# Routed experts on one core: 34 row tiles instead of 36, the mixed tiles cut into four 32-row quarters

### What does this kernel compute?

```python
scores = jax.nn.softmax(xf @ w_router, axis=-1)
expert_weights, expert_indices = jax.lax.top_k(scores, TOP_K)
cw = cw.at[jnp.arange(T)[:, None], expert_indices].add(expert_weights)
h = jax.nn.silu(jnp.einsum('td,edh->teh', xf, w1)) * jnp.einsum('td,edh->teh', xf, w3)
y = jnp.einsum('teh,ehd->ted', h, w2)
moe_out = jnp.einsum('te,ted->td', cw, y)
shared = jax.nn.silu(xf @ ws1) * (xf @ ws3) @ ws2
out = shared / (TOP_K + 1) + moe_out * (TOP_K / (TOP_K + 1))
```

### What does the change do?

The mixed tiles are cut into four quarters of 32 rows (`PART`, `PARTS`), each with an expert of its own. Fewer rows are lost to padding, and 34 slots always suffice: 18 of pairs, 7 whole and 9 mixed. The lead has 8 tiles (`MIXED0` = 1, only tile 4 is mixed); the rounds stay 8.

- The quarters' `w1` and `w3`: the first from the resident copies, the second by DMA as before (`part_weights`), the third copied by ACT and the fourth by DVE from the resident copies (`up_copy`, two copies of 128x1024 each, into `late` and into the space of `x_rows`). The quarters' `w2`: three ACT copies of 128x1024 (`down_copy`) instead of one.
- `quarters_mm` issues four matmuls with 32 columns each where `parts` issued two with 64.
- The scatter of a mixed tile splits by choice: the first add takes the rows that are their token's first expert, the second the others; each has 128 rows, and the rows that aren't its own go to the spare rows (`by_choice`). DVE works out both index columns (`meta_of(..., mixed=True)`, four small operations more).
- DVE's first `yo` of the first pair waits for the adds of all 8 lead tiles (before: of the first 8 of 10).

```diff
-HALF_T = P // 2
-SLOTS = ((2 * B * S + NE * (HALF_T - 1)) // HALF_T + 1) // 2
+PART = 32
+PARTS = P // PART
+SLOTS = ((2 * B * S + NE * (PART - 1)) // PART + PARTS - 1) // PARTS
...
-            def load_second(s):
...
+            def part_weights(slot, sig, free):
+                sp.wait_ge(q[sig], free)
+                e = sp.value_load(sei[PART:PART + 1, bass.ds(slot, 1)], min_val=0, max_val=NE - 1)
+                up_weights(e, up_of_part[1], "h_ld")
...
-            def halves(buf, done):
-                accumulate(to[buf][0:HALF_T, 0:1], yo[buf][0:HALF_T, :])
+            def by_choice(buf, done):
+                accumulate(to[buf][:, 0:1], yo[buf])
                 pool.wait_ge(q["e_add"], done + 16)
-                accumulate(to2[buf][:, 0:1], yo[buf][HALF_T:P, :])
+                accumulate(to2[buf][:, 0:1], yo[buf])
...
+            def parts_there(k):
+                pe.wait_ge(q["h_ld"], 32 * k + 32)
+                pe.wait_ge(q["h_ua"], 2 * k + 2)
+                pe.wait_ge(q["h_uv"], 2 * k + 2)
+
+            def quarters_mm(o, left, weights, start, stop):
+
+                for h, w in enumerate(weights):
+                    rows = slice(PART * h, PART * h + PART)
+                    last = mm(o[rows, :], left[:, rows], w, start, stop)
                 return last
...
-                pe.wait_ge(q["h_w2"], MIXED0 + 1 + j)
+                pe.wait_ge(q["h_w2"], (PARTS - 1) * (MIXED0 + 1) + (PARTS - 1) * j)
...
+            def round_rest(j, downs_free):
+                slot = ONE + WHOLE + j
+                pair_silu(j, (0,))
+                act.wait_ge(q["e_h"], 2 * LEAD + 2 * j + 2)
+                e = part_expert(2, slot + 1)
+                up_copy(e, 0)
+                pair_silu(j, (1,))
+                up_copy(e, 1)
+                pair_silu(j, (2,))
+                act.wait_ge(q["e_y"], downs_free)
+                down_copy(1, slot)
+                pair_silu(j, (3,))
+                down_copy(2, slot)
                 mixed_ht(j)
+                down_copy(3, slot)
                 mixed_xt(j + 1)
                 pair_xt(j + 1)
...
-                        dve.wait_ge(q["e_add"], adds(EARLY + 4))
+                        dve.wait_ge(q["e_add"], adds(LEAD))
...
+            def pair_hidden(j):
+                pair_hh(j, (0,))
+                dve.wait_ge(q["e_h"], 2 * LEAD + 2 * j + 2)
+                e = part_expert(ONE + WHOLE + j + 1)
+                up_copy(e, 0)
+                pair_hh(j, (1,))
+                up_copy(e, 1)
+                pair_hh(j, (2, 3))
```

More of the change, by code:

```diff
@@ L275, in build @@
         spare = work[:, 7392 - RW:7392]
-        slot_meta = sb("slot_tokens", [SLOTS, 2])
+        slot_meta = cut(work, 6672, [SLOTS, 3])
         to = [masks[:, 2624 + k:2625 + k].bitcast(U32) for k in range(4)]
-        to2 = [masks[0:HALF_T, 2632 + k:2633 + k].bitcast(U32) for k in range(4)]
+        to2 = [masks[:, 2632 + k:2633 + k].bitcast(U32) for k in range(4)]
+        far_row = cut(masks, 2640, [1])
         rows_in = nc.dram_tensor("expert_rows", (SLOTS * P, RW), F32, kind="Internal").ap()
@@ L548, in _ @@
                 if is_mixed(n):
-                    halves(n % 4, adds(n))
+                    by_choice(n % 4, adds(n))
                 else:
@@ L1234, in mixed_up @@
                     for m in range(KD):
-                        own = w13[:, bass.ds(e, 1), w, m, :].rearrange("p a n -> p (a n)")
-                        last = parts(ps[:, w, :], xgT[0], m, own, wb[1][:, w, m, :], m, KD)
+                        last = quarters_mm(ps[:, w, :], xgT[0][:, m, :], up_parts(e, w, m), m == 0, m == KD - 1)
                     last.then_inc(q["e_h"], 1)
@@ L2167, in slots @@
                 seq(v.tensor_tensor(esc[:], esc[:], lg[:], ALU.add))
[L2168 removed]
+                seq(v.scalar_tensor_tensor(rank[:], esc[:], float(PART), order, ALU.mult, ALU.add))
                 for k in range(2):
@@ L2244, in _, with meta_of @@
             s_out(3, 1)
-            def meta_of(slot, turn_n, rows, ready, each=1):
+            def meta_of(slot, turn_n, rows, ready, each=1, mixed=False):
                 meta = slot_meta[:, bass.ds(slot, 1), :].rearrange("p a n -> p (a n)")
+                token, nowhere = rows[:, D:D + 1], con[:, C_SP:C_SP + 1]
+                if mixed:
+                    v.tensor_tensor(far_row, token, nowhere, ALU.subtract).then_inc(q["e_pick"], 1)
+                    dve.wait_ge(q["e_pick"], turn_n + 1)
+                    turn_n = turn_n + 1
+                    v.scalar_tensor_tensor(meta[:, 0:1], rows[:, D + 3:D + 4], sexp[:, bass.ds(slot, 1)], far_row,
+                                           ALU.is_equal, ALU.mult)
                 v.scalar_tensor_tensor(meta[:, 1:2], rows[:, D + 3:D + 4], sexp[:, bass.ds(slot, 1)],
                                        rows[:, D + 2:D + 3], ALU.is_equal, ALU.mult).then_inc(q["e_pick"], 1)
-                v.tensor_copy(meta[:, 0:1], rows[:, D:D + 1])
+                if mixed:
+                    dve.wait_ge(q["e_pick"], turn_n + 1)
+                    v.tensor_tensor(meta[:, 2:3], token, meta[:, 0:1], ALU.subtract)
+                    v.tensor_tensor(meta[:, 0:1], meta[:, 0:1], nowhere, ALU.add)
+                else:
+                    v.tensor_copy(meta[:, 0:1], token)
                 dve.wait_ge(q["e_pick"], turn_n + 1)
@@ L2258, in e_meta @@
                 dve.wait_ge(q[f"e_ld{k}"], 16 * (i + 1))
-                meta_of(slot_of(s), s, xg[k], "e_meta")
+                meta_of(slot_of(s), s + sum(is_mixed(n) for n in range(s)), xg[k], "e_meta", mixed=is_mixed(s))
             def metas(j, mixed=True):
@@ L2362, in _ @@
                 e_step(n)
+                if n == EARLY - 2:
+                    dve.wait_ge(q["st_out"], 16 * (NG + 1))
+                    e = part_expert(slot_of(EARLY))
+                    for w in range(2):
+                        up_copy(e, w)
+                if n == EARLY + 2:
+                    dve.wait_ge(q["e_h"], 2 * (EARLY + 1))
+                    e = part_expert(ONE + WHOLE)
+                    for w in range(2):
+                        up_copy(e, w)
             metas(0)
```

184 lines of the change are left out of this document (94 added, 90 removed).

### What does the profiler show before the change?

The page is one execution under the profiler, slowest core; times in us unless marked ns, Lnnn a source line. Parts: engine busy times, 40 slices in busy tenths (PEclk is TensorE's granted clock), DMA queues, the critical chain, the costliest instruction groups (busy, mean ns, idle before and its releaser), DMA issues.

```text
span 705.9 us, 11236 instructions
## 1 busy us (share of the span) xinstructions
PE 686.2 (97%) x3616; PEld 475.1 (67%) x3617; DVE 384.3 (54%) x951; ACT 286.5 (41%) x599; POOL 132.7 (19%) x111
## 2 busy tenths in 40 slices
PE   7999999999999999999999999999999999999995
PEld 6677777777753444588999746656555777777774
DVE  4688877788723454688777657222332433333331
ACT  3555434543544645666777541111323222222220
POOL 3100000000000000600000103561124333343333
PEclk9999999999999999899999999999999999999998
DMA  9770000000052000003900201422662566666632
GB/s 292 195 254 28 1 0 0 0 0 0 1 171 68 0 5 4 1 1 137 341 0 1 89 2 39 150 92 77 201 195 55 161 149 179 176 175 174 159 84 34
DMA packets 54933, 65.15 MB, mean 92 GB/s; under 512 B 11582, under 2 KB 37904, under 8 KB 54894
## 3 DMA queue, kind: packets, MB, share of 16 engines
q1 hardware_dynamic: 47806, 55.31, 23.8%
q0 software_dynamic: 7088, 9.35, 7.7%
HBM read 48.48 MB, written 16.00 MB: 91 GB/s over the span
## 4 chain that ended last, share of the span: by engine, by line
PE 89%; DVE 4%; issue 2%; DMA 2%; ACT 2%; POOL 1%; POOLq 1%; SPq 0%; DVEq 0%; ACTq 0%
PE ps L576 78%; PE ps L579 10%; DMA early<-in_wq0T 1%; DVE stats L1728 1%; POOL out_rows L534 1%; DMA out_rows<-masks 1%; DVE x_rows L1992 0%; ACT work L1306 0%; DVE work L2019 0%; DMA work<-expert_rows 0%; DVE x_rows L2028 0%; POOLq L553 0%; POOLq L134 0%; ACT middle L1318 0%; DVE work L1861 0%
## 5 line engine op out<-in xcount | busy, mean ns | idle before, releaser
L576 PE MATMUL ps<-middle,work 128*128 128x256 f32 (+4 forms) x656 | 177.4, 420 | 1.2 <-ACT work L1306 0.8
L1306 ACT ACTIVATE work<-ps 128x512 f32<-128x512 f32 (+3 forms) x209 | 83.0, 437 | 182.5 <-PE ps L579 169.5
L576 PEld LDWEIGHTS ps<-middle,work 128*128 128x128 f32 (+1 forms) x656 | 115.8, 183 | 49.6 <-issue 30.5
L576 PE MATMUL ps<-late,work 32*128 32x154 f32 (+5 forms) x880 | 140.2, 346 | 0.6 <-ACT work L1306 0.6
L534 POOL DMA_INDIRECT out_rows<-masks x47 | 70.4, 1498 | 153.4 <-DMA out_rows<-masks 61.1
L576 PEld LDWEIGHTS ps<-late,work 128*128 128x128 f32 (+2 forms) x880 | 92.5, 179 | 6.9 <-issue 3.9
L576 PE MATMUL ps<-work,late 128*128 128x256 f32 (+1 forms) x416 | 83.7, 355 | 0.5 <-ACT work L1306 0.5
L579 PE MATMUL ps<-consts_sb,work 128*128 128x128 f32 (+1 forms) x564 | 80.3, 276 | 1.8 <-DVE work L2019 1.2
L500 POOL TENSOR_TENSOR rstd<-var_eps,minus_half 128x8 f32<-128x8 f32 (+1 forms) x10 | 13.9, 1391 | 360.7 <-DVE var_eps L1743 360.7
L576 PEld LDWEIGHTS ps<-work,late 128*128 128x128 f32 x416 | 70.3, 193 | 14.8 <-issue 5.9
L579 PEld LDWEIGHTS ps<-consts_sb,work 128*128 128x128 f32 (+1 forms) x564 | 65.2, 140 | 22.1 <-issue 11.8
(11 more groups left out here) (226 smaller groups left out, 716.0 us busy)
## 6 DMA issues: line engine op xcount, KB each, us to landing
late<-in_w SPq DMA_DIRECT2D x40, 512.0 KB, 4.2
early<-in_w SPq DMA_DIRECT2D x16, 512.0 KB, 10.1
expert_rows<-work SPq DMA_DIRECT2D x36, 130.0 KB, 2.7
work<-expert_rows SPq DMA_DIRECT2D x36, 130.0 KB, 2.6
middle<-in_w SPq DMA_DIRECT2D x8, 512.0 KB, 7.9
out_rows<-x_rows SPq DMA_DIRECT2D x4, 512.0 KB, 3.3
x_rows<-in_x SPq DMA_DIRECT2D x2, 768.0 KB, 10.0
late<-in_ws SPq DMA_DIRECT2D x3, 512.0 KB, 4.0
```

What stands on the lines that cost most here:

```text
L576: return nc.tensor.matmul(o, l, r, start=start, stop=stop, **kw)
L1306: return nc.scalar.activation(o, i, ACT.Copy)
```

### How long did it take before?

| what | value |
|---|---|
| runs of the kernel | 709.13, 708.01, 704.76 us; median 708.01 us |
| profiled execution, first to last instruction | 705.9 us, 2.1 us under the median and inside the runs |
| PE busy | 686.2 us, 97% of the span |
| DVE, ACT, POOL busy | 384.3, 286.5, 132.7 us |
| lead | from 494.4 us to about 552.5 us |
| rounds and last pair | from there to 705.9 us |

### What was expected?

The prediction saw two almost equal clocks, PE's and POOL's, with POOL's adds setting the end. Span 705.9 - 12.5 + 2.6 + 0.9 = 696.9 us, plus 2.1 to the median, gave 699.0; likeliest 697 to 701, range 695 to 707.

### Did it help?

The edit saved 1.2% of the run time.

| | median | runs | against before |
|---|---|---|---|
| before | 706.38 us | 704.53 to 709.13 | |
| after | 697.17 us | 695.46 to 699.51 | 0.988, 95% interval 0.985 to 0.990 |

The changed kernel is 1.2% faster; the prediction was 699.0 us, with 697 to 701 as its likeliest stretch. Its profiled execution has a span of 694.5 us, against 705.9.

A forecast was written before the change was run, and what follows sets the result against it.

The forecast's parts named there:

- POOL keeps up: Rival on POOL's rounds: adds stay undisturbed, a round takes 16.9 us, the lag is nil; 696.2 us, chance 0.18.
- Two lead tiles: Term for the lead on PE: two mixed tiles less at 6.27 us each, -12.5 us.
- DVE's new wait for the eighth lead tile's add: Step at the first pair on DVE: the wait costs it one landing, once, and the total 0.
- Four column groups: Term for mixed tiles' matmuls on PE: four groups of 32 columns share one slot as two did, 0 us.
- 1.26 slots for a slot: Estimate from the page for mixed matmuls on PE: slots 1.26 times as long, 13 us more, the change worth nothing.
- Both rivals on sharing: Mixed matmuls on PE: groups share a slot less well, 702.3 us, chance 0.07; no sharing beyond two, 744.7 us, 0.05.
- Weights copied by ACT and DVE: Term for the mixed tiles' weight copies: ready before PE asks, ACT's with 0.1 to 0.9 us of cover; 0 us.
- DVE's copies hold POOL's adds: Rival in the rounds: add issues wait for DVE's copies, some 0.8 us a round, 6.4 in all; 705.4 us, chance 0.13.
- An add that waits on POOL while a copy runs: Sign in the profile, on POOL beside a weight copy, by which the prediction would be wrong.
- Adds of 128 rows: Term for mixed tiles' adds on POOL: longer landings, 2.6 us later start of the last ones plus 0.9 tail, +3.5.
- the bound of 7.1: Upper limit for how late the last mixed tile's adds start on POOL: 0 to 7.1 us, 2.6 expected.
- POOL's round at 17.65 us: Step in the adds' term: two longer adds raise POOL's round from 16.25 us, against PE's 16.96; 0.7 behind each round.

The follow-up runs named there:

- e5: The kernel before with its mixed tiles' matmuls issued as four groups of 32 columns instead of two of 64: 704.26 us, 0.999 of before.
- e3: The changed kernel without DVE's two weight copies per mixed tile, the fourth quarter reading the third's w1 and w3: 698.0 us, 0.988 of before.
- e1: The changed kernel itself, measured again: 697.97 us, 0.988 of the kernel before.
- e2: The changed kernel with mixed tiles' adds cut from 128 to 64 rows, the other rows left out of the output: 690.57 us, 0.980 of before.
- e6: The kernel before with both adds of each mixed tile lengthened to 128 rows and sent to the spare rows: 713.14 us, 1.010 of before.
- e7: The changed kernel with the pairs' w1 and w3 copied by ACT from resident weights instead of brought by two DMAs: 692.38 us, 0.982 of before.
- e10: The same kernel as e7, measured once more: 692.43 us, 0.983 of the kernel before.

### Why was the prediction right?

The time lies in the range, and at the lower edge of the forecast's 697 to 701; 696.2, the value of the rival by which POOL keeps up, is as near. The two are told apart by the traces and not by the time. By terms:

- **Two lead tiles, -12.5:** 12.8 by DVE's first mixed result, 13.0 by its last. DVE's new wait for the eighth lead tile's add came (2.2 us) and cost nothing, as forecast: POOL's first pair starts 15.3 us earlier than before, like DVE's first mixed result.
- **Four column groups, 0:** 0, by the 3.58 us of up and by e5. The estimate of 1.26 slots for a slot, worked out from the Trainium skill's TensorE: Matmul & The Clock Gate (Part 3, Measured speedup vs the span model), isn't borne out here for four groups of 32: a slot stayed a slot. Both rivals on sharing are out.
- **Weights copied by ACT and DVE, 0:** 0. PE waits for none of them, and e3 shows no price for DVE's. On ACT the third copy of `w2` started 7.2 us behind the pair's first silu (575.52, then 582.74) and ended with 1.06 at 583.8; that is 8.3 us behind it against the 8.7 to 9.5 that I had worked out, since the reads of registers took less than I had allowed.
- **DVE's copies hold POOL's adds (rival):** the mechanism exists and its price was mis-sized. I took 0.8 us in every round; it is what is left of a 0.69 us copy when the two happen to meet, 0.13 to 0.46 us three times in this execution, 0.95 us in all. An add that waits on POOL while a copy runs was named as a sign of being wrong; it came, and was too small to matter. In the Trainium skill, SBUF — State Buffer (SBUF: two separate sides) says that such a copy locks GpSimd out for its length: the lengthened issues agree with that.
- **POOL keeps up (rival):** out. From the second pair on POOL never waited for DVE in the rounds, as forecast.
- **Adds of 128 rows, +3.5:** in the first profile 3.9 of late start (forecast 2.6) and 22.1 - 22.0 = 0.1 of tail (forecast 0.9), 4.0 in all. The tail's 0.1 comes about as I had allowed: the add of 5.68 us in the earlier trace rows was a slow one already. But e1's profile has 7.6 of late start, beyond the bound of 7.1. e2 and e6 put the rows by themselves at 7.4 and 8.0 in the medians, and at 694.5 - 689.0 = 5.5 and 698.0 - 689.0 = 9.0 by the spans of the kernel after against e2. The term was too small.

The way in which that lag builds up was wrong, and this is the step to learn from. I had POOL's round at 17.65 us, falling behind by 0.7 in every round. In the first profile the five rounds from the second to the seventh pair take (655.05 - 570.44) / 5 = 16.92 us each, no longer than PE's 16.96. Against e7, where POOL isn't late, the kernel after is 1.7 us late at the second pair, 1.6 to 1.9 at all pairs up to the seventh, and 3.9 at the last mixed tile, behind the one landing of 6.23 us in the chain above. In e1 the lag grows from 1.6 to 7.6, mostly by three landings of 5.1, 7.6 and 6.0 us. So it comes in steps, each a slow landing, and that their sum came near the forecast in the first profile is luck.

What was mis-sized is the 0.7 us per add. It is the difference of undisturbed landings, and the profiles bear it out: 3.1 us for 64 rows, 3.7 for 128. But I held the rest of a round fixed. The second add of a mixed tile landed after 4.5 to 5.9 us in the rounds of the first profile, and e7 shows that the pairs' transfers were worth 4.2 to 7.7 us (5.6 in the medians). The median of 4.5 that I read off for 64 rows under transfers mixed two kinds: of those six adds four have 64 rows (4.3 to 5.2 us) and two are a pair's (3.8 and 3.9). The traffic was in the rows, and larger than I read it.

The total came out nearly right by luck as well. The profile of before had a clock stretch of 2.5 to 3.0 us in its 705.9, which I carried along as if it were a fixed part; without it the same sum would have been 696.0 to 696.5. The medians of 697.2 and 698.0 lie above that; the larger lag and clock stretches in some of those runs can both fill the gap, and the runs don't divide it between them.

### What carries over to other kernels?

A queue of dependent transfers that goes round in the time of the busiest engine is a second clock: a share of 97% on PE says nothing of which of the two ends last, and a cut in PE's work shifts the end to the other. Before such a cut, lay the period of the string beside the engine's period, and take landings under traffic, not undisturbed ones, for it. Ask also how it falls behind: here by single slow landings and not by a little each round. And before the span of one profile goes into a sum, look whether its clock is that of the other executions. And where weights lie in SBUF already, an engine with idle time can copy them; besides the copy's own price, count what the DMA in its place did to the transfers that something waits for.

### What did the runs show of the hardware that wasn't expected?

- Four column groups of 32, each with weights and rows of its own, ran in the time of one in float32: 3.58 us for the up of a mixed tile, 0.45 us for a slot, with start times 0.02 us apart.
- An indirect add of 128 rows of 1 KB landed in 3.6 to 3.7 us at best. Beside 512 KB weight transfers single ones took up to 7.6 us, with the pairs' transfers taken away up to 4.9 (e7 and e10).
- The clock's stretch at 1.2 GHz came in the profiled execution of the kernel before (3.0 us dear) and in e3's (1.9), and in none of the other ten, behind the same activity of PE. What decides it stays open; no run here was made for it.
- Why the adds slow down beside the transfers (the queue's descriptors or memory) stays open too; e7 shows only that with less of the traffic they are faster.
